# First attention: TensorE's and ScalarE's steps in another order, and the output bias as a matmul

### What is the reference?

```python
def _L0_xattn_ref(decoder_input, encoder_output, mask, Wq, bq, Wk, bk, Wv, bv, Wo, bo):
    q = _split_heads(decoder_input @ Wq + bq)
    k = _split_heads(encoder_output @ Wk + bk)
    v = _split_heads(encoder_output @ Wv + bv)
    score = jnp.einsum('bhqd,bhkd->bhqk', q, k) / jnp.sqrt(jnp.float32(K))
    score = score * mask
    score = jnp.where(score == 0, jnp.float32(-1000000000.0), score)
    align = jax.nn.softmax(score, axis=-1)
    ctx = jnp.einsum('bhqk,bhkd->bhqd', align, v)
    ctx = ctx.transpose(0, 2, 1, 3).reshape(decoder_input.shape[0], -1, D)
    return ctx @ Wo + bo
...
x = x + _L0_xattn_ref(_layernorm(x, axis=-1), ctx_1024, mask_Bx1xSxS2_fk0, ...)
x = x + _L0_ffn_ref(_layernorm(x, axis=-1), ...)
...
```

### Which lines change?

On TensorE, the scores of a pair's first tile move from the head of their iteration to the iteration before, ahead of the weighing; the second tile's scores move ahead of the first turn (transposes of the probabilities), and the query projection moves between the two turns. On ScalarE, the first copy-out moves ahead of the logarithm, the query's copy moves between the copy-outs, and the normalisation ahead of the exponents. The bias is kept as 64 times its value in a high and a low half-precision row of `bias_parts` (the other 30 rows are zero), and a matmul of 32 ones rows with it opens the accumulation of each tile's projection. GpSimd's addition is gone.

```diff
@@ -207,7 +207,9 @@
         value_bias = st.sb("value_bias", [32, D], F32)
-        bias = st.sb("bias", [P, D], F32)
+        bias = st.sb("bias", [2, D], F32)
+        bias_high = st.sb("bias_high", [2, D], F16)
+        bias_parts = st.sb("bias_parts", [32, D], F16)
         parity = st.sb("parity", [P, 2], F32)
@@ -308,12 +310,13 @@
                 pool.wait_ge(s["cleared"], 5)
+                nc.gpsimd.memset(bias_parts[:, :], 0.0).then_inc(s["bias_parts"], 1)
+                pool.wait_ge(s["bias_parts"], 1)
                 for e in range(2):
                     rows = slice(KEYS * e, KEYS * (e + 1))
                     nc.gpsimd.memset(parity[rows, e:e + 1], 1.0).then_inc(s["cleared"], 1)
                     nc.gpsimd.memset(ones_pair[rows, HD * e:HD * (e + 1)], 1.0).then_inc(s["cleared"], 1)
                 pool.wait_ge(s["cleared"], 9)
-                pool.wait_ge(loaded["bias"], 16)
                 for n in range(SC, N + OT):
@@ -325,11 +328,6 @@
                         nc.gpsimd.tensor_tensor(o_parts[:, u % 2, 1], heads_out[:, u % 2], o_parts[:, u % 2, 0], ALU.subtract).then_inc(s["o_lo"], 1)
-                    if live(n, SC):
-                        u = n - SC
-                        pool.wait_ge(s["normed"], u + 1)
-                        rows = g.res[:, PAIR * u:PAIR * (u + 1), :]
-                        nc.gpsimd.tensor_tensor(rows, rows, bc(bias[:, :], 1, PAIR), ALU.add).then_inc(s["biased"], 1)
 
@@ -400,16 +398,6 @@
                 for n in range(N + OUT):
-                    if live(n, SC):
-                        u = n - SC
-                        pe.wait_ge(s["q_kept"], u + 1)
-                        if u == 0:
-                            pe.wait_ge(s["kbd_early"], KC)
-                        if u == EARLY * TPB // PAIR:
-                            pe.wait_ge(s["kbd"], KC)
-                        if u == HALF * TPB // PAIR:
-                            pe.wait_ge(s["kbd"], 3 * KC)
-                        score(u, 0)
                     if live(n, OUT):
@@ -418,18 +406,19 @@
                         pe.wait_ge(s["o_lo"], u + 1)
+                        if u == 0:
+                            pe.wait_ge(s["bias_parts"], 4)
                         for t in range(PAIR):
+                            nc.tensor.matmul(ps_y[:, t], g.ones_rows[:, :], bias_parts[:, :], start=True, stop=False)
                             for k in range(KC):
                                 for i, (a, b) in enumerate(PASSES):
                                     last = nc.tensor.matmul(ps_y[:, t], o_parts[:, u % 2, a, k, P * t:P * (t + 1)], wo[:, b, k],
-                                                            start=(k == 0 and i == 0), stop=(k == KC - 1 and i == 2))
+                                                            start=False, stop=(k == KC - 1 and i == 2))
                         last.then_inc(s["projected"], 1)
-                    if live(n, PT):
-                        turn(n - PT, 0)
                     if live(n, SC):
                         score(n - SC, 1)
                     if live(n, PT):
-                        turn(n - PT, 1)
+                        turn(n - PT, 0)
                     if live(n, QP):
@@ -442,6 +431,8 @@
                         last.then_inc(s["q"], 1)
+                    if live(n, PT):
+                        turn(n - PT, 1)
                     if live(n, HT):
@@ -453,6 +444,16 @@
                         last.then_inc(s["h_t"], 1)
+                    if live(n + 1, SC):
+                        u = n + 1 - SC
+                        pe.wait_ge(s["q_kept"], u + 1)
+                        if u == 0:
+                            pe.wait_ge(s["kbd_early"], KC)
+                        if u == EARLY * TPB // PAIR:
+                            pe.wait_ge(s["kbd"], KC)
+                        if u == HALF * TPB // PAIR:
+                            pe.wait_ge(s["kbd"], 3 * KC)
+                        score(u, 0)
                     if n == 2:
@@ -500,6 +501,16 @@
 
+                def normalise(u):
+                    act.wait_ge(s["stats"], 1 + (u >= STATS[1].start // PAIR) + (u >= STATS[2].start // PAIR))
+                    if u >= 2:
+                        act.wait_ge(s["h_t"], u - 1)
+                    for t in range(PAIR):
+                        tile = PAIR * u + t
+                        last = nc.scalar.activation(normed[:, u % 2, t], g.res[:, tile, :], ACT.Identity, bias=g.shift[:, tile:tile + 1],
+                                                    scale=g.rstd[:, tile:tile + 1])
+                    last.then_inc(s["normed"], 1)
+
                 def exponent(u, t):
@@ -510,6 +521,8 @@
                 for n in range(N + OUT):
+                    if live(n, PT):
+                        copy_out(n - PT, 0)
                     if live(n, OT):
@@ -518,15 +531,6 @@
                         nc.scalar.activation(inverse[:, :, :], inverse[:, :, :], ACT.Exp, scale=-1.0).then_inc(s["recip"], 1)
-                    if live(n, PT):
-                        copy_out(n - PT, 0)
-                        copy_out(n - PT, 1)
-                    if live(n, OT):
-                        u = n - OT
-                        act.wait_ge(s["heads"], u + 1)
-                        if u >= 2:
-                            act.wait_ge(s["projected"], u - 1)
-                        nc.scalar.copy(o_parts[:, u % 2, 0], heads_out[:, u % 2]).then_inc(s["o_hi"], 1)
                     if live(n, QP):
@@ -535,25 +539,25 @@
                         last.then_inc(s["q_kept"], 1)
+                    if live(n, PT):
+                        copy_out(n - PT, 1)
+                    if live(n, OT):
+                        u = n - OT
+                        act.wait_ge(s["heads"], u + 1)
+                        if u >= 2:
+                            act.wait_ge(s["projected"], u - 1)
+                        nc.scalar.copy(o_parts[:, u % 2, 0], heads_out[:, u % 2]).then_inc(s["o_hi"], 1)
                     if live(n, HT):
                         u = n - HT
                         act.wait_ge(s["h_t"], u + 1)
                         if u >= 2:
                             act.wait_ge(s["q"], u - 1)
                         nc.scalar.copy(h_rows[:, u % 2], ps_h[:, :, :]).then_inc(s["h_kept"], 1)
+                    if live(n, 0) and n != SC:
+                        normalise(n)
                     if live(n, SC):
                         exponent(n - SC, 0)
                         exponent(n - SC, 1)
-                    if live(n, 0):
-                        u = n
-                        act.wait_ge(s["stats"], 1 + (u >= STATS[1].start // PAIR) + (u >= STATS[2].start // PAIR))
-                        if u >= 2:
-                            act.wait_ge(s["h_t"], u - 1)
-                        for t in range(PAIR):
-                            tile = PAIR * u + t
-                            last = nc.scalar.activation(normed[:, u % 2, t], g.res[:, tile, :], ACT.Identity, bias=g.shift[:, tile:tile + 1],
-                                                        scale=g.rstd[:, tile:tile + 1])
-                        last.then_inc(s["normed"], 1)
                     if n == 2:
@@ -563,6 +567,7 @@
                         store_values(1)
+                        normalise(SC)
                     if n == PT:
@@ -630,7 +635,6 @@
                         dve.wait_ge(s["projected"], u + 1)
-                        dve.wait_ge(s["biased"], u + 1)
                         rows = g.res[:, PAIR * u:PAIR * (u + 1), :]
@@ -647,6 +651,15 @@
                         nc.vector.scalar_tensor_tensor(wo[:, 1], w_o[:, :, :], WS, wo[:, 0], ALU.mult, ALU.subtract).then_inc(s["w_lo"], 1)
+                    if n == 3:
+                        dve.wait_ge(loaded["bias"], 16)
+                        dve.wait_ge(s["bias_parts"], 1)
+                        nc.vector.tensor_scalar(bias_high[:, :], bias[:, :], WS, None, ALU.mult).then_inc(s["bias_parts"], 1)
+                        dve.wait_ge(s["bias_parts"], 2)
+                        nc.vector.scalar_tensor_tensor(bias_parts[0:2, :], bias[:, :], WS, bias_high[:, :], ALU.mult,
+                                                       ALU.subtract).then_inc(s["bias_parts"], 1)
+                        dve.wait_ge(s["bias_parts"], 3)
+                        nc.vector.tensor_copy(bias_parts[0:1, :], bias_high[0:1, :]).then_inc(s["bias_parts"], 1)
                     if n in BN_AT:
```

More of the change, by code:

```diff
@@ L226, in first_attention @@
             "stat_steps", "stats", "normed", "h_t", "h_kept", "q", "q_kept", "scores", "masked", "fill",
-            "biased",
+            "bias_parts",
             "w_hi", "w_lo", "o_hi", "o_lo",
```

### What does the profiler show before the change?

One profiled execution on the slowest core, in us unless ns is written; L12 is line 12 of the kernel. 1 busy time (PEld: TensorE's weight loads), 2 busy tenths in 40 slices (PEclk: granted clock), 3 DMA queues, 4 the chain that ended last, 5 costly groups with the idle time before them and its releaser, 6 DMA issues. The chain is left out here.

```text
span 963.7 us, 14428 instructions; the slowest of 8 cores (956.7 to 963.7 us)
## 1 busy us (share of the span) xinstructions
PE 724.0 (75%) x5216; PEld 469.1 (49%) x5216; DVE 772.3 (80%) x1226; ACT 582.6 (60%) x865; POOL 353.3 (37%) x252
## 2 busy tenths in 40 slices
PE   3877868888888888744657666629926896899995
PEld 1555656666666666522222232225424583465553
DVE  3468898888888888949999999955668765888885
ACT  2366776777777777544778989845732543344431
POOL 1034345566656666639999000020005011000000
PEclk8698999999999999986989999968958797999999
DMA  7700000000000000023222000000041000011101
GB/s 224 231 4 6 7 4 6 31 29 6 7 9 7 7 6 4 1 80 128 78 73 80 12 0 1 1 22 1 1 135 50 1 2 1 17 51 52 63 1 45
DMA packets 36785, 35.76 MB, mean 37 GB/s; under 512 B 12258, under 2 KB 33124, under 8 KB 36708
## 3 DMA queue, kind: packets, MB, share of 16 engines
q1 hardware_dynamic: 35972, 34.25, 11.4%
q0 software_dynamic: 192, 0.52, 0.2%
q10 hardware_dynamic: 544, 0.00, 0.0%
HBM read 24.28 MB, written 10.49 MB: 36 GB/s over the span
## 5 line engine op out<-in xcount | busy, mean ns | idle before, releaser
L323 POOL TENSOR_TENSOR first_probs<-first_row_min,first_probs 128x1024 f32<-128x1024 f32 x64 | 120.4, 1902 | 190.4 <-DVE first_row_min L610 190.4
L939 PE MATMUL psum<-w_gu,ffn_in_h 128*128 128x512 f16 x384 | 99.7, 400 | 61.9 <-ACT ffn_in_h L1025 45.0
L600 DVE SCALAR_TENSOR_TENSOR first_probs<-psum,first_mask 128x1024 f32<-128x1024 f32 x64 | 77.9, 1217 | 47.8 <-PE psum L368 47.8
L1035 ACT ACTIVATE ffn_x<-psum 128x1536 f16<-128x1536 f32 x64 | 93.9, 1468 | 27.8 <-DVE ffn_in_fold L1167 25.1
L382 PE MATMUL psum<-ident,first_probs 128*128 128x128 f32 x512 | 71.3, 284 | 45.3 <-ACT first_probs_t L501 39.8
L505 ACT ACTIVATE first_probs<-first_probs 128x1024 f32<-128x1024 f32 x64 | 67.7, 1059 | 57.4 <-POOL first_probs L323 57.4
L1652 PE MATMUL psum<-res 128*128 128x512 f16 x408 | 97.7, 391 | 0.0
L603 DVE SCALAR_TENSOR_TENSOR first_probs<-first_probs 128x1024 f32<-128x1024 f32 x64 | 90.9, 1421 | 2.2
L939 PEld LDWEIGHTS psum<-w_gu,ffn_in_h 128*128 128x128 f16 x384 | 34.1, 101 | 119.2 <-ACT ffn_in_h L1025 52.7
L382 PEld LDWEIGHTS psum<-ident,first_probs 128*128 128x128 f32 x512 | 58.7, 145 | 59.6 <-issue 52.7
L368 PE MATMUL psum<-wide,first_q_rows 64*128 64x256 f32 x512 | 74.9, 412 | 12.5 <-DVE first_probs L600 12.5
(11 more groups left out here) (296 smaller groups left out, 1490.4 us busy)
## 6 DMA issues: line engine op xcount, KB each, us to landing
res<-x SPq DMA_DIRECT2D x16, 512.0 KB, 9.1
h_spill<-res SPq DMA_DIRECT2D x32, 256.0 KB, 2.2
res<-expert_cols SPq DMA_DIRECT2D x17, 384.0 KB, 3.3
first_mask<-mask SPq DMA_DIRECT2D x32, 64.0 KB, 1.9
wide<-ctx_T SPq DMA_DIRECT2D x2, 512.0 KB, 7.3
x_spill<-res SPq DMA_DIRECT2D x2, 512.0 KB, 2.8
wide<-x_spill SPq DMA_DIRECT2D x2, 512.0 KB, 6.2
out<-wide SPq DMA_DIRECT2D x8, 128.0 KB, 1.9
```

The costliest lines, as they stand in the source:

```text
L323: nc.gpsimd.tensor_tensor(v, bc(row_min[:, u % 2, t], 2, KEYS), v, ALU.subtract).then_inc(s["shifted"], 1)
L600: nc.vector.scalar_tensor_tensor(v, ps_s[:, :, :], -SCALE / ABSENT, bc(mask[:, u % MASKS, t], 1, HEADS), ALU.mult, ALU.mult).then_inc(s["m ...
L939: last = nc.tensor.matmul(g.psum[:, 3 * j + b, :], h16[:, n % 2, k, j, :], w_gu[:, 0, k, S * b:S * (b + 1)], start=(k == 0), stop=(k == KC ...
L1035: nc.scalar.activation(x[:, n % 2, j, GATE:UP + 1, :].rearrange("p m n -> p (m n)"), banks, ACT.Abs, scale=1.0 / WS)
```

### How fast was the old version?

| what | value |
|---|---|
| median of 3 runs | 966.34 us (965.12 to 978.38) |
| profiled execution, its own time | 965.51 us |
| its span, first to last instruction, slowest core | 963.7 us |
| spans of the 8 cores | 956.7 to 963.7 us |
| mean granted TensorE clock | 0.915 to 0.923 |
| TensorE busy | 724.0 us (75%) |
| VectorE busy | 772.3 us (80%) |
| ScalarE busy | 582.6 us (60%) |
| GpSimd busy | 353.3 us (37%) |
| row minima of the first attention, first and last start | 44.7 and 406.8 us |

### Did it help?

The edit saved 3.4% of the run time.

| | before | changed |
|---|---|---|
| median of 6 runs | 966.59 us | 937.51 us (933.72 to 940.40) |
| ratio, with its 95% interval | | 0.9664 (0.9605 to 0.9723) |
| span of the slowest core | 963.7 us | 932.7 us |
| VectorE busy in the span | 80% | 83% |
| TensorE busy in the span | 75% | 78% |

What follows compares the result with a forecast made beforehand. VectorE and TensorE were taken to bound the first attention together. At 9.85 us per pair instead of 10.76, 22 us plus 4 us end it 26 us earlier, the next stage unchanged: 940 us, range 926 to 953.

Steps and rivals of the forecast that it cites:

- VectorE's 1.33 us of waiting goes, once the first tile's scores are made ahead of the weighing: First attention, VectorE before its mask steps: the 1.33 us standstill per pair goes, so VectorE needs 9.43 us instead of 10.76.
- TensorE idles 1.25 us per pair for the copy-out, and the query projection fills it: First attention, TensorE waiting for ScalarE's copy-outs: filling about 1.25 us per pair leaves 9.5 us before the bias matmuls.
- two bias matmuls cost TensorE 0.12 us each: TensorE's projection of a pair: two added bias matmuls at 0.12 us each bring its loop from 9.5 to about 9.75 us.
- the 9.85 that went into the sum: Forecast period of a pair in the first attention: 9.85 us, as three close loops leave some waiting.
- GpSimd's addition was off the path, and its removal can only spare VectorE some sharing: First attention, GpSimd's bias addition: held to be off the path; removal could only spare VectorE some sharing, no size given.
- 0.9 us in 24 undisturbed pairs, 4 us in the 8 early ones: First attention's saving: 0.9 us x 24 undisturbed pairs = 22 us, plus an estimated 4 us in 8 early pairs, which wait too.
- The strongest way to end within 2%: ScalarE's logarithm behind first copy-out and later exponents: VectorE waits, a pair costs 10.2 us, 15 us saved, 951 us; within 2% 0.25.

### Why was the prediction right, and which of its steps missed?

The forecast was 940 us (926 to 953), and the kernel took 937.5. The sign, the place and the size held. Two terms of the sum missed in opposite directions, so it is luck that 937.5 lies so near 940: 22 us were forecast for the 24 later pairs and 17 came, 4 us for the early ones and about 12 came. Two of the reasons did not hold as they were put.

**The main cause.** The gain of 29 us is in the main TensorE's order. With that order alone (ScalarE and the bias as before) the kernel took 941.7 us, ratio 0.970 against 0.966 for the whole change, and a pair of tiles cost 9.995 us. ScalarE's order alone lengthened the pair to 11.00 us and left the kernel at 966.3 us; the bias by matmul alone made the kernel a little slower, 973.2 us, ratio 1.0045 (1.0005 to 1.0086). The intervals of the whole change and of TensorE's order alone overlap, but the traces show where some 3 us between them lie: not in the steady pairs, which cost 10.0 us in both, but in the first seven steps, 93.8 to 95.0 us over the eight cores with TensorE's order alone and 91.4 to 91.8 us with the whole change. With both orders new and the addition kept these steps took 95.1 to 97.9 us, so it is the form of the bias that gives them: 1.1 us is traced below to GpSimd's addition, the rest is not.

**The step: VectorE's 1.33 us of waiting goes, once the first tile's scores are made ahead of the weighing.** In the whole change it went. As a cause by itself it failed: with only these scores moved a pair cost 10.72 us against 10.76. The wait came back as 0.84 us in front of the second tile's scores, which stood behind the projection and the first turn. Moving both tiles' scores gave 10.29 us, moving only the query projection between the turns 10.38, and all three 9.995. The engine that binds had its waits in two places, and a move that cures one hands the time to the other.

**The step: TensorE idles 1.25 us per pair for the copy-out, and the query projection fills it.** Right for the whole change: that wait fell from 39.8 to 1.2 us in the run. The query fills all but 0.33 us per pair of it, as the kernel with TensorE's order alone shows, and ScalarE's earlier copy-out takes the rest. TensorE's stream without bias matmuls needs 10.00 - 0.53 = 9.47 us, where 9.5 was forecast.

**The step: two bias matmuls cost TensorE 0.12 us each.** This term was mis-sized. The projection takes 1.94 us with them and 1.41 without, so each costs 0.26 us. The stream became 10.00 us instead of 9.75, above the 9.85 that went into the sum. With the bias left out altogether a pair cost 9.645 us and the kernel 928.7 us, so these matmuls did bind. The price shows where the shape changes: within a tile's six full matmuls the starts are 0.11 us apart, a bias matmul of 32 rows is followed by the next start after 0.21 us, and the gap in front of it is 0.21 us too. No run varies the shape alone. The Trainium skill says in "TensorEngine Tiling (Array Packing)", Key Properties, that changing the tiling mode drains TensorE; the trace agrees, with some 0.1 us lost on either side of each bias matmul.

**The step: GpSimd's addition was off the path, and its removal can only spare VectorE some sharing.** This step failed. VectorE's fill steps took 97.0 us in the run where they had taken 90.9, and with no bias work at all VectorE, busy in 158.85 of 160 us, needed 9.645 us per pair where 9.43 was forecast. At the faster pace the first fill step of a steady pair meets GpSimd's subtraction in full, and 1.66 us became 1.98. In the changed kernel:

```profile
238.16 1.90 POOL L326 TENSOR_TENSOR first_probs<-first_row_min,first_probs 128x1024 f32<-128x1024 f32 x1
239.16 1.98 DVE L608 SCALAR_TENSOR_TENSOR first_probs<-first_probs 128x1024 f32<-128x1024 f32 x1
...
240.01 2.15 POOL L330 TENSOR_TENSOR wide<-wide 128x512 f16<-128x512 f32 x1
...
242.90 1.23 DVE L608 SCALAR_TENSOR_TENSOR first_probs<-first_probs 128x1024 f32<-128x1024 f32 x1
```

GpSimd's subtraction ends at 240.06. The fill step, which reads the same tile twice from SBUF and whose record starts at 239.16, ends 1.08 us after that, at 241.14; GpSimd's next instruction, recorded from 240.01, ends 1.02 us after the fill step. Alone they take 1.23 and 1.16 us. Each waited for the whole of the other. The mask step, which takes its large input from PSUM, stayed at 1.21 us beside the same GpSimd instruction. The Trainium skill states this in "SBUF — State Buffer", SBUF: two separate sides: a VectorE operation with two SBUF inputs and a GpSimd operation that reads SBUF hold a shared pair of ports in turn, as "an exclusive lock, not a bandwidth split". The trace agrees, with 0.75 us added to a fill step of 1.23.

The addition did matter for VectorE: with both orders new and the addition kept, the second fill step took 1.58 us, VectorE was busy without a break, and a pair cost 9.99 us. The matmul form costs TensorE 0.53 us and spares VectorE 0.35, and both forms end at 10.0 us.

In the early pairs the addition was on the path. There a small VectorE operation on the row statistics, with two inputs from SBUF, meets GpSimd's first addition. In the kernel before, then in the changed kernel:

```profile
49.79 1.32 POOL L332 TENSOR_TENSOR res<-res,first_bias 128x512 f32<-128x512 f32 x1
...
49.90 1.26 DVE L144 TENSOR_TENSOR var<-stats 128x16 f32<-128x16 f32 x1
```

```profile
48.19 0.18 DVE L144 TENSOR_TENSOR var<-stats 128x16 f32<-128x16 f32 x1
```

The chain of statistics, and the next pair's mask step behind it, start 1.1 us later for it. The step from the first pair to the second took 14.5 us in both kernels with TensorE's new order and the addition, and 13.4 us with the addition gone, with bias matmuls or without.

**The step: 0.9 us in 24 undisturbed pairs, 4 us in the 8 early ones.** The 24 pairs gave 17 us, not 22: 0.76 us per pair makes 18, and the last two steps gained only 0.35 us each. The early ones gave about 12 us, not 4: this was the other mis-sized term, and it made up for the first by luck. Their seven steps took 103.9 to 105.3 us over the eight cores before, 93.8 to 95.0 us with TensorE's order alone and 95.3 to 96.5 us with ScalarE's order alone: either order by itself ends most of the early waits. Two of these waits are read here from the trace of the kernel before. At the second pair, in the kernel before, the second tile's scores stood behind the first turn, which waited for ScalarE's one-off copies (of keys and values):

```profile
52.44 1.13 PE L368 MATMUL psum<-wide,first_q_rows 64*128 64x256 f32 x8
...
57.85 0.66 PE L382 MATMUL psum<-ident,first_probs 128*128 128x128 f32 x4 [3.70 <-ACT first_vbd L490]
...
58.44 1.53 PE L368 MATMUL psum<-wide,first_q_rows 64*128 64x256 f32 x8
...
60.01 1.23 DVE L600 SCALAR_TENSOR_TENSOR first_probs<-psum,first_mask 128x1024 f32<-128x1024 f32 x1 [3.24 <-PE psum L368]
```

That wait of 3.70 us was passed on to VectorE as 3.24 us. The scores behind it took 1.53 us in place of 1.13, at a granted clock of 0.63 from 58 to 62 us. In the changed kernel these scores stand in front of the turn, and the step from the first pair's row minimum to the second's took 13.4 us instead of 17.7. ScalarE's order alone, in which the normalisation no longer holds up these copies, brought the same step to 14.5 us. Then, at about 90 us, TensorE stood idle for 3.97 us before a turn in the kernel before, and its clock fell:

```profile
91.40 1.94 PE L382 MATMUL psum<-ident,first_probs 128*128 128x128 f32 x8 [3.97 <-ACT first_probs_t L501]
...
93.13 3.61 PE L442 MATMUL psum<-first_h_rows,wq 128*128 128x256 f32 x8
...
101.36 1.04 PE L382 MATMUL psum<-ident,first_probs 128*128 128x128 f32 x8
...
104.86 1.89 PE L442 MATMUL psum<-first_h_rows,wq 128*128 128x256 f32 x8
```

```profile
80.00:120.00 40.00, 30.87 (x250) 22.88 (x249) 34.75 (x49) 29.19 (x51) 19.55 (x13) 0.88 0.03 7
```

The same eight transposes take 1.94 us there and 1.04 later, the query projection 3.61 and 1.89: the lower level, 1.2 GHz, and then the higher, 2.4 GHz. From 80 to 120 us the granted clock was 0.87 or 0.88 on all eight cores before and 1.00 on all eight after. That step between pairs took 15.1 us and now takes 10.8. What of this is the clock and what the idle time itself was not separated.

**The strongest way to end within 2%: ScalarE's logarithm comes late and VectorE waits for the heads.** VectorE does wait there, but 0.27 us per pair, and it is not the bound: taking the bias matmuls away shortened the pair from 10.00 to 9.645 us with the logarithm where it was.

### What carries over to other kernels?

In a software pipeline whose engines run in program order, look for every place where the binding engine waits in one period, and judge the moves together: the move of the first tile's scores alone gave 0.04 us per pair, that of the query projection 0.38, and all three 0.76. Before moving work to the engine that will bind next, price it from a row of the same shape and with its neighbours, since a short matmul of another shape cost 0.26 us and not 0.12. The undisturbed middle of a stage is not all of it: the 8 early pairs out of 32 gave 12 of 29 us. There an engine can be on the path that looks idle enough later: GpSimd's addition cost 1.1 us at one step of the early pairs.

### What did the runs show of the hardware that was not expected?

- A 32-row matmul of 256 columns between full ones takes 0.26 us of TensorE's stream at full clock, where a full one takes 0.11 us.
- VectorE's and GpSimd's records start before the wait for the shared ports is over: 1.98 us for a step of 1.23, 2.15 us for one of 1.16, and 1.26 us for a statistics step of 0.18. The duration of a row thus holds a wait that the lists of waits do not show.
- The pipeline can settle in a pattern of two periods: with the first tile's scores moved the pairs alternate between 10.58 and 10.87 us, with both scores moved between 10.05 and 10.52 us, with the query alone between 10.00 and 10.76, with the bias alone between 10.37 and 11.61.
